# Edge layer: the sum and the ReLU become one GpSimd maximum per tile, with the rest carried by the bias matmul

**Trace summary.** How to read it: one execution, slowest core, us unless ns; L and a number is a source line. 1 busy time by engine, 2 the same in 40 slices (tenths; PEclk the granted TensorE clock), 3 DMA queues, 4 the chain that set the end, 5 groups by cost and what they waited for, 6 DMA issues and landing times.

```text
span 3124.2 us, 85052 instructions
## 1 busy us (share of the span) xinstructions
PE 2611.4 (84%) x19651; PEld 2392.1 (77%) x19986; DVE 2892.8 (93%) x10504; ACT 2912.5 (93%) x10915; POOL 2834.4 (91%) x2330
## 2 busy tenths in 40 slices
PE   5887888888888888888888888888888888888887
PEld 4775777777777777777777777777778777777776
DVE  5886799999999999999999999999999999999999
ACT  4987899999999999999999999999999999999998
POOL 2444899999999999999999999999999999999997
PEclk9999899999999999999999999999999999999999
DMA  3220000000000000000000000000000000000000
GB/s 96 85 81 21 1 2 1 2 2 2 2 1 2 2 2 2 1 2 2 2 2 1 2 2 2 2 1 2 2 2 1 2 2 2 2 1 2 2 2 3
DMA packets 53341, 26.41 MB, mean 8 GB/s; under 512 B 2624, under 2 KB 53312, under 8 KB 53312
## 3 DMA queue, kind: packets, MB, share of 16 engines
q1 hardware_dynamic: 53312, 26.09, 3.0%
HBM read 21.89 MB, written 4.19 MB: 8 GB/s over the span
## 4 chain that ended last, share of the span: by engine, by line
DVE 30%; PE 27%; issue 18%; POOL 16%; ACT 5%; DVEq 2%; POOLq 1%; DMA 0%; SPq 0%; ACTq 0%
DVE acc L942 23%; PE psum L432 19%; POOL sq L691 16%; PE psum L429 5%; DVE fin L896 3%; ACT y L462 2%; DVE ss L891 2%; DVEq L939 2%; DVE rs L919 1%; ACT att L499 1%; PE psum L287 1%; POOLq L674 1%; PE psum L374 1%; POOLq L697 0%; POOL hid L674 0%
## 5 line engine op out<-in xcount | busy, mean ns | idle before, releaser
L432 PEld LDWEIGHTS psum<-w2c,hid 128*128 128x128 f32 x16384 | 2161.8, 192 | 55.6
L432 PE MATMUL psum<-w2c,hid 128*128 128x128 f32 x16384 | 2160.8, 275 | 20.5 <-issue 0.4
L942 DVE SCALAR_TENSOR_TENSOR acc<-psum,wt,acc 128x128 f32<-128x128 f32 x8064 | 2147.1, 334 | 0.0
L674 POOL TENSOR_TENSOR hid<-aT_all,bT_all 128x1024 f32 (+1 forms) x1024 | 1943.1, 1898 | 26.5 <-issue 20.6
L567 ACT ACTIVATE hid<-hid 128x1024 f32<-128x1024 f32 x1024 | 1106.7, 1081 | 0.0
L580 ACT ACTIVATE junk<-psum 128x128 f32<-128x128 f32 x4096 | 1063.8, 298 | 0.3 <-PE psum L432 0.3
L429 PE MATMUL psum<-bias,ones 128*128 128x512 bf16 x1727 | 662.4, 384 | 401.9 <-DVE acc L942 399.6
L580 ACT ACTIVATION_READ_ACCUMULATOR junk<-psum 128x1 f32 x4096 | 940.9, 231 | 0.0
L691 POOL TENSOR_TENSOR sq<-sq 128x512 f32<-128x512 f32 x512 | 655.3, 1280 | 3.1 <-ACT sq L575 3.0
L429 PEld LDWEIGHTS psum<-bias,ones 128*128 128x128 bf16 x2048 | 196.9, 96 | 534.9 <-DVE acc L942 515.4
L575 ACT ACTIVATE sq<-psum 128x1024 f32<-128x1024 f32 x512 | 518.7, 1013 | 8.9 <-PE psum L432 2.9
(11 more groups left out here) (112 smaller groups left out, 1095.4 us busy)
## 6 DMA issues: line engine op xcount, KB each, us to landing
xq<-in_x_dram SPq DMA_DIRECT2D x16, 256.0 KB, 2.9
adjq<-in_adj_dram SPq DMA_DIRECT2D x16, 256.0 KB, 2.8
x_all<-in_x_dram SPq DMA_DIRECT2D x16, 256.0 KB, 3.4
adj_all<-in_adj_dram SPq DMA_DIRECT2D x16, 256.0 KB, 3.7
adjr<-in_adj_dram SPq DMA_DIRECT2D x16, 256.0 KB, 2.8
out_dram<-x_all SPq DMA_DIRECT2D x64, 64.0 KB, 1.5
w_sb<-in_L_gnn_W_dram SPq DMA_DIRECT2D x1, 128.0 KB, 2.0
e_w_sb<-in_L_gnn_W_dram SPq DMA_DIRECT2D x1, 128.0 KB, 2.3
```

The source lines that it names most:

```text
L432: last = nc.tensor.matmul(z_of(c, k * BANK + m), hid[:, piece % HR, (k * BANK + m) % PIECE, :], w2c[:, :], start=False, stop=(m == BANK - ...
L674: nc.gpsimd.tensor_tensor(hid[:, h % HR, :, :], aT_all[:, bass.ds(b, 1), :].to_broadcast([P, PIECE, P]), bT_all[:, bass.ds(b, 1), h * PIEC ...
L942: nc.vector.scalar_tensor_tensor(out=a, in0=z_of(c, m), scalar=wt[:, slot, m:m + 1], in1=before, op0=ALU.mult, op1=ALU.add).then_inc(s_acc, 1)
```

**Old kernel.**

| | before |
|---|---|
| time, median of 3 runs | 3125.41 us (3123.96 to 3125.71) |
| profiled execution, own time / span | 3125.98 us / 3124.2 us |
| granted TensorE clock | 0.992 of 2.4 GHz |
| busy: PE, DVE, ACT, POOL | 84%, 93%, 93%, 91% |
| GpSimd weighing, one per chunk (L699) | 223 ns |
| GpSimd scaling, two instructions per graph (L682, L684) | 454 and 456 ns |
| GpSimd addition of 512 columns in a layer (L655) | 1273 ns |
| VectorE reduction, one per chunk (L891) | 682 ns, after an idle wait for GpSimd's halving |
| VectorE reciprocal, one per chunk (L919) | 241 ns |
| VectorE finish, per graph: final sum (L896), normalisation (L908) | 1480 and 769 ns |

**Reference program.**

```python
hi = einsum('bsh,hk->bsk', x, W1[:H]);  hj = einsum('bsh,hk->bsk', x, W1[H:])
h = relu(hi[:, :, None, :] + hj[:, None, :, :] + b1)      # 128 x 128 pairs of each graph
y = _layernorm(einsum('bijk,kl->bijl', h, W2) + b2, gamma, beta)
out = einsum('bij,bijh->bih', adj, y)
x = _layernorm(x + out)
```

**Change tried.** Since max(a+b, 0) = b + max(a, -b), the kernel keeps -b (`nbT_all`) and GpSimd makes max(a, -b) for a tile in one tensor_scalar instruction (minimum with the largest float, then maximum with the column of -b). There is no ReLU on ScalarE. What is left, b times the centred W2 plus the bias, is one row of 128 numbers for each tile. The first stage computes these rows with a folded weight `w12` (`l3_rows`), splits each into three bf16 terms on ScalarE and GpSimd (`split`), and writes them to DRAM; SyncE reads a graph's rows back (48 partitions by 512 columns, two slots). The bias matmul of a bank takes them as its moving operand, with a selector matrix `sel` as its weights. ScalarE squares and sums all sixteen tiles singly, so GpSimd's halving and VectorE's reduction are gone; the square root of a chunk is taken after the first two squares of the next one. Pieces are four tiles instead of eight, with eight buffers instead of four. The GpSimd and SyncE loops over the graphs are unrolled, and the finish steps sit elsewhere in VectorE's order.

```diff
...
-    PIECE = 8
+    PIECE = BANK
     PIECES = P // PIECE
-    PER = J // PIECE
-    WIDE = 8
-    REDUCE_AT = 10
-    INVERT_AT = 12
-    HR = 4
-    AHEAD = 2
+    INVERT_AT = 13
+    FILL = 3.4028234663852886e38
+    HR = 8
+    HALF = J // 2
+    LATE = 2
 
     with ExitStack() as ctx:
...
+            def load_rows(b):
+                sp.wait_ge(s_cw, 16 * (b // G + 1))
+                if b >= 1:
+                    sp.wait_ge(s_rows, 16 * b)
+                if b >= 2:
+                    sp.wait_ge(s_z, PIECES * (b - 1))
+                sp.dma_start(rows[0:3 * PIECES, b % 2, :],
+                             c_rows[b:b + 1, :, :, :].rearrange("g s (k j) l -> (g s k) (j l)", j=BANK))\
+                    .then_inc(s_rows, 16)
+
...
+            nc.tensor.transpose(bank[1][:, 0:P], e_w1_sb[:, 1, :], ident[:, :]).then_inc(s_fold, 1)
+            pe.wait_ge(s_fold, 2)
+            nc.tensor.matmul(bank[2][:, 0:P], y1[:, 0, :], w2c[:, :], start=True, stop=True).then_inc(s_fold, 1)
+            pe.wait_ge(s_fold, 4)
...
+            def l3_rows(q, k=3):
+                pe.wait_ge(s_x3e, q + 1)
+                pe.wait_ge(s_d1, upto(q + 3))
+                nc.tensor.matmul(bank[k][:, :], ones16[:, :], bias16[:, 1, :, :], start=True, stop=False,
+                                 skip_group_check=True)
+                for g in range(G):
+                    last = nc.tensor.matmul(bank[k][:, g * P:(g + 1) * P],
+                                            x3T[:, g, :], w12[:, :], start=False, stop=(g == G - 1), skip_group_check=True)
+                last.then_inc(s_c, 1)
 
...
-            def edge_chunks(b, chunks, first):
+            def edge_chunks(b, chunks, slot, first):
                 for c in chunks:
+                    if c == 0:
+                        pe.wait_ge(s_rows, 16 * (b + 1))
                     for k in range(BANKS):
-                        piece = c * PER + k * BANK // PIECE
-                        if k * BANK % PIECE == 0:
-                            pe.wait_ge(s_hid, b * PIECES + piece + 1)
+                        piece = c * BANKS + k
+                        pe.wait_ge(s_hid, b * PIECES + piece + 1)
                         if not (first and c < 2):
 
                             pe.wait_ge(s_acc, b * P + (c - 2) * J + (k + 1) * BANK)
-                        nc.tensor.matmul(z_of(c, k * BANK, BANK), ones16[:, :], bias16[:, 1, :, :],
+                        nc.tensor.matmul(z_of(c, k * BANK, BANK), sel[:, piece, :], rows[:, slot, :],
                                          start=True, stop=False, skip_group_check=True)
                         for m in range(BANK):
                             last = nc.tensor.matmul(z_of(c, k * BANK + m),
-                                                    hid[:, piece % HR, (k * BANK + m) % PIECE, :], w2c[:, :],
+                                                    hid[:, piece % HR, m, :], w2c[:, :],
                                                     start=False, stop=(m == BANK - 1), skip_group_check=True)
                         last.then_inc(s_z, 1)
 
...
-                copy_bank(cols(bT_all, q), 7).then_inc(s_abe, 1)
+                nc.scalar.activation(cols(nbT_all, q), graphs_of(7), ACT.Copy, scale=-1.0).then_inc(s_abe, 1)
+
+            def l3_rows(q, k=3):
+                act.wait_ge(s_c, q + 1)
+                act.wait_ge(s_spl, 3 * q)
+                act.wait_ge(s_cw, 16 * q)
+                nc.scalar.activation(c16[:, :, 0, :], graphs_of(k), ACT.Copy)
+                copy_bank(cf[:, :, :], k).then_inc(s_cf, 1)
+
+            def l3_store_rows(q):
+                act.wait_ge(s_spl, 3 * (q + 1))
+                act.dma_start(c_rows[bass.ds(q * G, G), :, :, :].rearrange("g s j l -> j g s l"),
+                              c16[:, :, :, :]).then_inc(s_cw, 16)
...
-            def relu(n, h):
-                act.wait_ge(s_pre, n + 1)
-                nc.scalar.activation(hid[:, h % HR, :, :], hid[:, h % HR, :, :], ACT.Relu).then_inc(s_hid, 1)
-
-            SPLIT = 8
-
-            def squares(g, c, part):
+            def squares(g, c, first, last):
                 slot = c % 2
-                if part == 0:
-                    act.wait_ge(s_z, BANKS * g + (WIDE + BANK - 1) // BANK)
-                    nc.scalar.activation(sq[:, slot, :, :], z_of(c, 0, WIDE).rearrange("p (m l) -> p m l", m=WIDE),
-                                         ACT.Square).then_inc(s_sq, 1)
-                for m in (range(WIDE, SPLIT), range(SPLIT, J))[part]:
+                for m in range(first, last):
                     if m % BANK == 0:
                         act.wait_ge(s_z, BANKS * g + m // BANK + 1)
-                    last = nc.scalar.activation(junk[:, m - WIDE, :], z_of(c, m), ACT.Square,
-                                                accum_out=ss[:, slot, m:m + 1])
-                if part == 1:
-                    last.then_inc(s_ac, 1)
+                    ins = nc.scalar.activation(junk[m], z_of(c, m), ACT.Square, accum_out=ss[:, slot, m:m + 1])
+                    if m % HALF == HALF - 1:
+                        ins.then_inc(s_ac, 1)
 
             def deviation(g, c):
                 slot = c % 2
-                act.wait_ge(s_red, g + 1)
-                act.wait_ge(s_ac, g + 1)
+                act.wait_ge(s_ac, 2 * (g + 1))
                 nc.scalar.activation(sd[:, slot, :], ss[:, slot, :], ACT.Sqrt, bias=eps_c[:, 0:1], scale=1.0 / P)\
                     .then_inc(s_sd, 1)
 
@@ -593,32 +647,29 @@
                 act.wait_ge(s_fin, 3 * b + 3)
                 nc.scalar.activation(fsd[:, 0:1], fmv[:, 1:2], ACT.Sqrt, bias=eps_c[:, 0:1]).then_inc(s_fsd, 1)
 
-            def edge_chunks(b, chunks, first, last):
+            def edge_chunks(b, chunks, first):
                 for c in chunks:
                     g = b * CHUNKS + c
-                    for part in range(PER):
-                        squares(g, c, part)
-                        h = c * PER + part + AHEAD
-                        if not (last and h >= PIECES):
-                            relu(b * PIECES + h, h)
-                    deviation(g, c)
-                    if c == 5 and not first:
+                    act.wait_ge(s_ac, 2 * g - 1)
+                    squares(g, c, 0, LATE)
+                    deviation(g - 1, c - 1)
+                    squares(g, c, LATE, J)
...
+            def split(q):
+                zeros = zero_c[:, :].unsqueeze(2).to_broadcast([P, G, P])
+                pool.wait_ge(s_cf, q + 1)
+                nc.gpsimd.tensor_tensor(cf[:, :, :], cf[:, :, :], c16[:, :, 0, :], ALU.subtract).then_inc(s_spl, 1)
+                pool.wait_ge(s_spl, 3 * q + 1)
+                nc.gpsimd.tensor_tensor(c16[:, :, 1, :], cf[:, :, :], zeros, ALU.add).then_inc(s_spl, 1)
+                pool.wait_ge(s_spl, 3 * q + 2)
+                nc.gpsimd.tensor_tensor(c16[:, :, 2, :], cf[:, :, :], c16[:, :, 1, :], ALU.subtract).then_inc(s_spl, 1)
+
...
-            def sums(b, h, first):
-                if not (first and h < HR):
-
-                    pool.wait_ge(s_z, (b * PIECES + h - HR + 1) * (PIECE // BANK))
-                nc.gpsimd.tensor_tensor(hid[:, h % HR, :, :],
-                                        aT_all[:, bass.ds(b, 1), :].to_broadcast([P, PIECE, P]),
-                                        bT_all[:, bass.ds(b, 1), h * PIECE:(h + 1) * PIECE]
-                                        .rearrange("p g j -> p (g j)").unsqueeze(2).to_broadcast([P, PIECE, P]),
-                                        ALU.add).then_inc(s_pre, 1)
+            def hidden(b, h):
+                n = b * PIECES + h
+                if n >= HR:
+                    pool.wait_ge(s_z, n - HR + 1)
+                for m in range(PIECE):
+                    j = h * PIECE + m
+                    last = nc.gpsimd.tensor_scalar(hid[:, h % HR, m, :], aT_all[:, b, :], FILL,
+                                                   nbT_all[:, b, j:j + 1], ALU.min, ALU.max)
+                last.then_inc(s_hid, 1)
...
-            def halve(g, c):
-                slot = c % 2
-                pool.wait_ge(s_sq, g + 1)
-                nc.gpsimd.tensor_tensor(sq[:, slot, :, 0:P // 2], sq[:, slot, :, 0:P // 2], sq[:, slot, :, P // 2:P],
-                                        ALU.add).then_inc(s_half, 1)
-
-            def weigh(g, b, c, first):
-                slot = c % 2
...
-            SCALE_AT = 6
+                nc.gpsimd.tensor_tensor(wt[:, slot, :], rs[:, slot, :], adj_all[:, b, c * J:(c + 1) * J], ALU.mult)\
+                    .then_inc(s_wk, 1)
+
+            SCALE_AT = 4
+
             pool.wait_ge(s_abe, 1)
             pool.wait_ge(s_xp, GROUPS)
             for h in range(HR):
-                sums(0, h, True)
+                hidden(0, h)
             rsqrt(2, LAST)
-            halve(0, 0)
+            split(GROUPS - 2)
             pool.wait_ge(s_abe, GROUPS)
-            for h in range(HR, PIECES):
-                sums(0, h, True)
```

(177 more changed lines are left out.)

4 lines of the change are left out of this document (added).

**Estimate beforehand.** The edge layer's steady chunk period, with all three elementwise engines nearly full, was taken to bound the kernel. A 4.8 us chunk saves 270 us and the layer stage adds 30: 3125 - 270 + 30 = 2885 us, range 2790 to 3030.

**After the run.** Slower: a run takes 8.7% more time than it did.

The changed kernel takes 3390.03 us (six runs, 3386.99 to 3408.30) against 3124.68 us for the kernel before: the ratio is 1.0866, 95% interval 1.0837 to 1.0895. It is 8.7% slower. Two of its six runs lie near 3408 us and four near 3389 us; the profiled execution is one of the former (span 3406.4 us).

The account below looks back on a forecast made before the run.

Parts of the forecast that it names:

- a min-max instruction of one tile every 0.27 us on GpSimd: Edge layer, GpSimd: sixteen single-tile min-max instructions at 0.27 us make 4.3 us per chunk, 4.65 with weighing and scaling.
- The reference instruction: GpSimd: nearest one-input instruction of that shape, 0.294 us; successors overlap by a few hundredths, so 0.27 us a tile.
- The rival named: GpSimd's two-operation instruction costs like a two-input one, 0.45 us: 7.5 us per chunk, about 4270 us; slower had chance 0.12.
- The other engines: Edge layer, per chunk: VectorE falls to 4.5 to 4.65 us, ScalarE to 4.4, TensorE keeps about 4.5.
- the small allowance for waiting (4.8): Edge layer: four evenly filled engines wait on each other a little, so a chunk takes 4.8 us.
- The first stage: Layer stage before the edge layer: added matmuls, copies, store issue and GpSimd passes cost about 2 us per group, 30 us.
- The period before: Edge layer of the kernel before: 512 chunks in about 2730 us, 5.33 us each.

**Why the prediction was wrong.**

The prediction was 2885 us, faster, with 0.12 for slower; the kernel takes 3390 us.

- **The step that failed: a min-max instruction of one tile every 0.27 us on GpSimd.** It was taken from the 0.294 us of a single affine select of the same shape (a one-input instruction that ran once), minus a few hundredths for overlap. Measured, the instruction takes 0.369 us, overlaps its successor by 0.022 us and comes every 0.347 us: the overlap was right, the length was not. Sixteen of them need 5.55 us, with the weighing (about 0.2) and the scaling (about 0.1) 5.86 us, which is the measured period of a chunk, 5.86 us. This is the main cause of the slowdown: GpSimd is busy 99.8% of the edge layer and waits for nobody. With those instructions alone replaced by additions, one instruction for four tiles (which leaves out the maximum), the period fell to 4.63 us and the time to 2776.8 us, ratio 0.889 to the kernel before.
- **Why the estimate was low.** With half of the columns an instruction still comes every 0.287 us. By these two widths about 0.23 us of each is paid whatever its width, 16 times per chunk, where the kernel before paid a fixed part only four times per chunk (two sums, the halving, the weighing). Before, GpSimd made the sums of eight tiles in 1.90 us, 0.24 us a tile; the new form costs 0.35 us a tile. Sixteen tiles went from 3.8 to 5.55 us, which is more than the 1.28 us that dropping the halving saved. The Trainium skill, GPSIMD Engine Reference, section "Elementwise — side-by-side cycle accounting", gives 1.03 cycles per element for short bodies and counts the cycles at 1.2 GHz, which makes an estimate of 0.86 ns. The 0.94 ns per column found here is near it; most of the price, 0.23 of 0.347 us, lay outside the columns.
- **The reference instruction was no guide to a rate.** With a constant in place of the column of -b, the min-max instruction has exactly the 294 ns of that affine select, and still only one starts every 0.359 us, with GpSimd idle between them. With the maximum alone, without the minimum, one came every 0.575 us. So neither the length of a lone instruction nor a simpler sibling gave the price. Why the form with one operation is dearer, and where the idle time comes from, is open.
- **The rival named had the right term, but neither its size nor its reason is borne out.** "The min-max instruction costs like a two-input one, 0.45 us" made 4270 us; it costs 0.347 us. The break-even lay much lower: before, a chunk took 5.43 us, so 16 instructions plus 0.3 us were already slower above 0.32 us each. That bound can be worked out from the profile before. With a price that no row gave and that lay somewhere from 0.27 to 0.45 us, it called for even chances at best, in my reading, and not for 0.86.
- **The other engines: right.** VectorE at 4.5 to 4.65, ScalarE at 4.4 and TensorE at 4.5 us per chunk were forecast; with GpSimd relieved by the additions of four tiles they were busy 4.49, 4.46 and 4.46 us, the chunk took 4.63 us, and the small allowance for waiting (4.8) was more than needed. One gain had not been forecast: VectorE's final sum of two SBUF tiles, once per graph, took 1480 ns before, 824 ns with the additions of four tiles and 283 ns with the min-max instructions on GpSimd; why was not tested.
- **The first stage: mis-sized.** 30 us were allowed for the added work; the edge layer started 63 us later. The work was counted and the wait was not: ScalarE issued the store of the new rows (b's share, one row per tile) to DRAM right before a copy that overwrites the store's source buffer, and stood about 2.35 us in each step until it had landed. A step of the stage grew from 16.2 to 20.3 us, where 2 us had been allowed. With the store issued 3.4 us earlier in the step it took 17.3 us, the stage gave back 31 us and the time was 3355.3 us. The 1.1 us that stayed were less than the 2 us allowed; some 14 us or more of the 63 lie outside the steady steps, and where is open.
- **The period before** was taken as 5.33 us, from an edge layer of about 2730 us; from the first to the last accumulation it is 5.43 us. From 2885 us, the longer chunk adds (5.86 - 4.8) x 512 = 543 us, the stage 33 us, and this smaller error takes off 53 us: 3408 us, which is the profiled execution.

**What to carry to other kernels.**

When a change splits a wide instruction into many narrow ones, the fixed part per instruction decides (here some 0.23 of 0.347 us); before forecasting, work out the price at which the change breaks even (here 0.32 us) and set the chances by how surely the new form lies under it. Take a rate only from a run of the same form back to back, since the length of a lone record, or of a sibling with one operation less, can be off either way (0.294 and 0.575 us here, against 0.347 us). A transfer whose source buffer is written next belongs as early in the step as its data allow.

**What the runs showed of the hardware.**

A GpSimd tensor_scalar instruction on 128 x 128 float32 with one operation (maximum with a column) came every 0.575 us, with two (minimum with a constant, maximum with the column) every 0.347 us, and with two constants every 0.359 us though its record is 0.294 us. The changed form did not depend on its neighbours: 32 of them ran while VectorE was almost idle, and took (11.23 - 0.369)/31 = 0.350 us each:

```profile
...
369.19 11.23 POOL L745 TENSOR_SCALAR hid<-aT_all,nbT_all 128x128 f32<-128x128 f32 x32
...
```

VectorE's addition of two SBUF tiles, once per graph, followed the length of GpSimd's instructions. Its line in the kernel before, the changed one, and the one with additions of four tiles (GpSimd's hidden-tile instructions there take 1.90, 0.37 and 1.04 us):

```profile
...
L896 DVE TENSOR_TENSOR fin<-acc 128x128 f32<-128x128 f32 x64 | 94.7, 1480 | 0.0
...
```

```profile
...
L945 DVE TENSOR_TENSOR adjq<-xq 128x128 f32<-128x128 f32 x64 | 18.1, 283 | 0.0
...
```

```profile
...
L945 DVE TENSOR_TENSOR adjq<-xq 128x128 f32<-128x128 f32 x64 | 52.7, 824 | 0.0
...
```

It takes 1480, 283 and 824 ns. The Trainium skill, SBUF — State Buffer, section "SBUF: two separate sides", states that a VectorE instruction with two SBUF inputs and a GpSimd instruction exclude each other for the whole of an instruction; the first and third number agree with that, and the second shows no such wait. Whether that is due to the short instructions or to their single SBUF tile input was not tried.
